# Where two bias additions stand in the opening of a fused attention: the value bias products take the place of identity products

## The chip, the cores and the metric

The kernel runs on the 8 cores of one Trainium2 chip. The time is the device time of the slowest core in microseconds (us). Each core has five engines with instruction streams of their own: TensorE (PE in the rows; PEld are its weight loads), VectorE (DVE), ScalarE (ACT), GpSimd (POOL) and SyncE (SP, which here only issues transfers). They meet in semaphores: an instruction waits until a counter that another engine raises has reached a value.

## The reference

```
x = x + 0.5 * ffn(layernorm(x), ...)              # experts, top 8 of 64, and a shared one
x = x + attention(layernorm(x), qkv_w, qkv_b, out_w, out_b)
x = x + 0.5 * ffn(layernorm(x), ...)

attention: qkv = x @ qkv_w + qkv_b                # 16 heads of 64, sequence of 1024, batch of 4
           q, k = rope(q), rope(k)
           p = softmax(q k^T / 8)
           return (p v) @ out_w + out_b
```

All of it is in float32. A row of the softmax sums to one, so the bias of the values passes through it unchanged: it adds the one row `v_bias @ out_w` to every token. The kernel uses that. It keeps the bias out of the values and adds two rows to its own part of `x`: `out_b`, and `v_bias @ out_w`.

## The kernel before

Two cores share one of the four sequences; each has 512 query tokens of its own (four tiles of 128) and all 1024 keys. One program holds three stages: the first expert stage, the attention, the second expert stage. The stages are separate blocks with a barrier between them, so what the attention saves moves everything behind it.

The attention works in 8 units of two heads. A unit has 8 steps, one for each block of 128 keys, so the main loop has 64 steps, counted by `g`; an opening of nine steps, g = -9 to -1, stands before it. TensorE takes the main loop in double steps (g and g+1). In a double step it makes

- a score maximum's two products, `max_scores` (L1291), for the next unit, before the scores and again behind them. VectorE reduces each (`pair_max`, L1117), and `max_ps` is one buffer: TensorE waits until the reduction before has read it;
- two blocks of scores, `scores` (L1334 to L1342), which ScalarE turns into exponentials (`exps`, L987) four buffers deep;
- two blocks of values, `values` (L1354), for the two steps before these, into `o_ps`;
- now and then a projection of queries or keys, `project` (L1234 to L1236), for the unit after the next. Such an "item" goes on through ScalarE (`raw_rows`, L974), four transfers of SyncE that exchange rows (`swap`, L848), GpSimd (`sin_term`, L894), VectorE (`cos_term` L1096, `add_terms` L1103), ScalarE (`high_part`, L965) and VectorE (`low_part`, L1111). An item is written (unit, number), for instance (2, 0).

The order on each engine is written out by hand: each engine loops over g and asks what is due at this step, by tables such as `ITEM_AT` and `BIAS_AT`. Each engine works strictly in that order.

The change touches these pieces. `widen` (ScalarE, L1009) spreads the value bias over 128 columns. `value_bias` (TensorE, L1275) multiplies it with the output weights, in 8 products of 128x128 that add up in the first 128 columns of `o_ps`; it stands at the end of the double step g = 0, 1 (`BIAS_AT` = 1). `add_bias` (VectorE) adds `out_b` (L1069) and then the products' row (L1071) to `x_sb`; it stands at g = 2. `values(0)` overwrites `o_ps`, so it waits for `bias_done`, which the second addition sets (L1349). In `turn_max(0)`, at g = -1, TensorE waits for the maxima of unit 0, and `keep_busy` (L97) multiplies the identity 7 times into `o_ps` ahead of that wait; their result is not used.

Of the kernel before, what the change touches and what calls it, by code (L numbers as in the profile page):

```python
# [24 lines left out]
TILES_ALL, TILES_OWN = SEQ // P, OWN // P  # L25
# [62 lines left out]
        evacuate(g)  # L88


WARM_FIRST, WARM_LOGITS, WARM_ATTENTION, WARM_SCORES = (17, 8), (8, 0), 22, 7


def keep_busy(nc, bank, ident, n):
# [566 lines left out]
DIMS = HEADS * HD  # L661

OUT_FROM, EARLY_OUT = KB * (UNITS - 1), UNITS - 2
BIAS_AT = 1
EXCHANGED = UNITS

MINE = [slice(0, HD), slice(HD, 2 * HD)]
# [20 lines left out]
def attention_stage(nc, sem_of, name, x_sb, arena, early_in, ident, dram, rden_dram):  # L688

    with ExitStack() as ctx:  # L690
# [239 lines left out]
        @block.scalar  # L930
        def _(act):
            def split_high(U):
                act.wait_ge(w_in[U % 2], 16 * (U // 2 + U % 2))

                wait(act, proj_done, ITEMS * (U - 1))
                nc.scalar.activation(w_hi[:, U % 2, :], w_raw[:, U % 2, :], ACT.Copy).then_inc(w_half, 1)

            act.wait_ge(early_in, EARLY_LOADS)
            nc.scalar.activation(w_hi[:, 0, :], w0_raw, ACT.Copy).then_inc(w_half, 1)
            nc.scalar.activation(we_hi, we_raw, ACT.Copy).then_inc(w_half, 1)  # L940
            act.wait_ge(var_ready, 1)
            nc.scalar.activation(stat[:, 2, :], stat[:, 0, :], ACT.Sqrt).then_inc(std_ready, 1)
            nc.scalar.activation(wv_hi[:], wv_raw, ACT.Copy).then_inc(wv_half, 1)
            for g in range(KH):
                act.wait_ge(xt_done, g + 1)
                nc.scalar.activation(x_hi[:, half_cols(g)], max_ps[:, g, :], ACT.Copy).then_inc(xt_hi, 1)

            nc.scalar.activation(warm[:], stat[:, 0, 0:1], ACT.Exp)
            split_high(1)

            def high_part(U, j):
                kind, half = ITEM[j]
                q, cols = ITEMS * U + j, half_cols(half)
                act.wait_ge(add_done, q + 1)
                if U == 1 and kind == "k":

                    act.wait_ge(v_done, V_GROUPS)
                if kind == "q":
                    wait(act, st_done, KB * (U - Q_RING + 1))
                    dst = q_hi[U % Q_RING]  # L960
                else:
                    wait(act, st_done, KB * (U - 2) + (half + 1) * KB // KH)
                    dst = k_hi[U % 2]
                src = item_ps[j] if U == 0 else turned[:]
                nc.scalar.activation(dst[:, cols], src, ACT.Copy).then_inc(hi_done, 1)  # L965

            def raw_rows(U, j):

                q = ITEMS * U + j
                act.wait_ge(proj_done, q + 1)  # L970

                wait(act, add_done, q - 1)
                bias = qk_bias[:, U, int(ITEM[j][0] == "q"):int(ITEM[j][0] == "q") + 1]
                nc.scalar.activation(t[:, swaps(q) % 2, 0, :], proj_ps(U), ACT.Identity, bias=bias).then_inc(raw_done, 1)  # L974

            def values_out(v):

                n, half = divmod(v, 2)
                act.wait_ge(v_done, v + 1)
                nc.scalar.activation(vp[:, n, half_cols(half)], v_ps[v % V_BANKS], ACT.Copy).then_inc(v_act, 1)  # L980

            def exps(g):
                act.wait_ge(st_done, g + 1)
                if g >= RING:
                    act.wait_ge(pv_done, g - RING + 1)
                    wait_read(act, *main_at(g - RING))
                nc.scalar.activation(p[:, g % RING, :, :], st[g % 2][:], ACT.Exp, scale=HD ** -0.5).then_inc(exp_done, 1)  # L987

            def row(U):

                act.wait_ge(fin_done, U + 1)
                wait(act, st_done, KB * (U - 1))
                nc.scalar.activation(neg_row[U % 2][:], row_ps, ACT.Copy).then_inc(row_done, 1)

            def out_copy(U):
                act.wait_ge(pv_done, KB * (U + 1))

                wait(act, norm_done, U - 1)
                nc.scalar.activation(oc[:, U % 2, :], o_ps[:], ACT.Copy).then_inc(o_copied, 1)

            def den_copy(U):
                act.wait_ge(den_done, U + 1)

                wait(act, den_turned, 2 * 16 * U)
                nc.scalar.activation(den[:], den_ps, ACT.Copy).then_inc(den_copied, 1)

            def widen():
                act.wait_ge(const_in, 16 * 2)
                nc.scalar.activation(v_wide, v_bias[:].unsqueeze(2).broadcast_to([P, UNITS, P]), ACT.Copy).then_inc(wide_done, 1)  # L1009

            for v in range(2):
                values_out(v)
            high_part(0, 0)
            for v in range(2, 4):
                values_out(v)
            high_part(0, 1)
            for v in range(4, V_BEFORE):
                values_out(v)
            for g in range(FIRST, LAST):
                if g == FIRST + 2:  # L1020
                    high_part(0, 2)
                if g == 0:
                    widen()
                if item_at(g - RAW_AFTER) is not None and (g < 0 or g % 2 == 0):
                    raw_rows(*item_at(g - RAW_AFTER))
                high = item_due(g, HIGH_AFTER)
                if high is not None and high[1] == 1:
                    high_part(*high)
                if main_at(g) is not None:
                    exps(g)  # L1030
                if back_at(g, DEN_COPY_AT) is not None:
                    den_copy(back_at(g, DEN_COPY_AT))
                for v in v_at(g):
                    values_out(v)
                if unit_at(g, TURN_AT) is not None:
                    row(unit_at(g, TURN_AT))
                if unit_at(g, COPY_AT) is not None:
                    out_copy(unit_at(g, COPY_AT))
                if high is not None and high[1] == 2:
                    high_part(*high)  # L1040
                if item_at(g - RAW_AFTER) is not None and g > 0 and g % 2 == 1:
                    raw_rows(*item_at(g - RAW_AFTER))
                if high is not None and high[1] == 0:
                    high_part(*high)
                if unit_at(g, SPLIT_HIGH_AT) is not None and unit_at(g, SPLIT_HIGH_AT) >= 2:
                    split_high(unit_at(g, SPLIT_HIGH_AT))

        @block.vector
        def _(dve):
# [12 lines left out]

            layernorm(dve, nc, x_sb[:], tmp, xn, stat, seq, var_ready, std_ready, xn_ready, x_low)

            def add_bias():

                dve.wait_ge(const_in, 16 * 2)
                own = x_sb[:, 0:TILES_OWN, :]
                seq(nc.vector.tensor_tensor(own, own, out_b[:].unsqueeze(1).broadcast_to([P, TILES_OWN, P]), ALU.add))  # L1069
                dve.wait_ge(vb_done, 1)  # L1070
                nc.vector.tensor_tensor(own, own, o_ps[:, 0:P].unsqueeze(1).broadcast_to([P, TILES_OWN, P]),  # L1071
                                        ALU.add).then_inc(bias_done, 1)
# [97 lines left out]
            for g in range(FIRST, LAST):  # L1170
# [7 lines left out]
                    low_part(*item_due(g, LOW_AFTER))  # L1178
                if item_due(g, COS_AFTER) is not None:
                    cos_term(*item_due(g, COS_AFTER))  # L1180
                if g == BIAS_AT + 1:
                    add_bias()
                if unit_at(g, FIRST_SUM) is not None:
                    first_sum(unit_at(g, FIRST_SUM))
                for at in LAST_DVE_SUMS:
# [26 lines left out]
        def _(pe):  # L1212
# [82 lines left out]
            def turn_max(U):  # L1295
                if U == 0:
                    pe.wait_ge(v_act, V_GROUPS - 1)
                    keep_busy(nc, o_ps, ident, WARM_SCORES)
                pe.wait_ge(neg_done, U + 1)
                if U == 0:  # L1300
                    pe.wait_ge(v_act, V_GROUPS)
                    pe.wait_ge(raw_done, ITEMS)
                else:
                    pe.wait_ge(exp_done, KB * U)
                for qt in range(QT):
                    last = nc.tensor.transpose(row_ps[:, qt * P:(qt + 1) * P], neg[:, qt, :], ident[:])
                last.then_inc(fin_done, 1)
# [98 lines left out]
            for g in range(0, KB * UNITS + 1, 2):  # L1406
# [20 lines left out]
                        values(step - 2)  # L1427

                for step in both:
                    if step == BIAS_AT:  # L1430
                        value_bias()
                    if unit_at(step, TURN_AT) is not None:
                        turn_max(unit_at(step, TURN_AT))
                    if item_at(step) is not None and not ahead:
                        project(*item_at(step))
                    if 0 <= step - OUT_FROM < EARLY_OUT:
                        output(step - OUT_FROM)
# [96 lines left out]
```

## Time and profile before

| | us |
|---|---|
| time, median of 3 runs | 499.28 (499.21 to 499.98) |
| time of the profiled execution | 496.81 |
| its span, first to last instruction, slowest core (core 5) | 495.0 |
| spans of the 8 cores | 491.4 to 495.0 |
| attention stage on core 5 | about 170 to 402 |
| PE busy in the span | 459.2 (93%) |
| DVE / ACT / POOL busy | 357.2 (72%) / 288.3 (58%) / 273.6 (55%) |

The profile is one execution. Its times count from the first instruction of the core shown. A row of a timeline is one instruction or several merged ones: start, duration, engine, line, what is written and read, count, and in brackets how long the engine had been idle and what ended that. An fp32 product counts as two. Matmuls overlap: the distance between two starts is their cost, not the duration. Two starts of 128x512 products lie 0.23 us apart. A waits row reads: who waited for whom, sum in us, how often, longest. A windows row has the stretch, and for each engine the busy time with the number of instructions, then the clock granted to TensorE as a share of the full one, and the DMA share.

### The profile page before, as it was taken

The numbers are of one execution on the slowest core, as the hardware profiler recorded it, in microseconds if no ns is written. First come the engines' busy times: TensorE is split into PE (matmuls) and PEld (weight loads), VectorE is DVE, ScalarE is ACT, GpSimd is POOL, SyncE is SP. The second block draws the span as 40 slices with busy tenths as digits, with TensorE's granted clock in tenths as the row PEclk, the third lists the DMA queues.
The fourth block names the chain that finished last, engine by engine and source line by source line (L and its number), as shares of the span: only waits on it lengthen the run. The fifth ranks groups of instructions, "written<-read, shape, count | busy, mean of one in ns | idle before, by whom it ended". The sixth has DMA issues, their size and how long they took to land. (4 is left out here: it accounts for less than half of the span.)

```text
span 495.0 us, 7381 instructions; the slowest of 8 cores (491.4 to 495.0 us)
## 1 busy us (share of the span) xinstructions
PE 459.2 (93%) x2324; PEld 313.1 (63%) x2324; DVE 357.2 (72%) x601; ACT 288.3 (58%) x473; POOL 273.6 (55%) x199
## 2 busy tenths in 40 slices
PE   3998999999999889789999999999999987999996
PEld 3876778888887666554444545444445556778874
DVE  4588887777777587887878888778851376487663
ACT  2696666666665565536556556555644338877763
POOL 1428876666664421247685958676774101387663
PEclk9999999999999999999999999999999999999999
DMA  5208556676437011112122212111200117396510
GB/s 155 92 1 185 160 154 173 173 175 171 129 107 230 13 17 37 38 27 48 38 45 60 53 45 51 47 45 43 44 1 23 23 31 232 72 286 175 134 44 21
DMA packets 30646, 44.53 MB, mean 90 GB/s; under 512 B 9168, under 2 KB 20560, under 8 KB 30480
## 3 DMA queue, kind: packets, MB, share of 16 engines
q1 hardware_dynamic: 30608, 44.06, 34.6%
q8 instruction: 19, 0.31, 0.3%
q14 instruction: 19, 0.16, 0.1%
HBM read 37.83 MB, written 0.68 MB: 78 GB/s over the span
## 5 line engine op out<-in xcount | busy, mean ns | idle before, releaser
L303 POOL TENSOR_TENSOR ffn_h_lo<-ffn_h,ffn_h_hi 128x512 fp32r<-128x512 f32 x60 | 78.0, 1300 | 51.2 <-ACT ffn_h_hi L367 51.2
L1117 DVE TENSOR_REDUCE attn_mx<-attn_max 128x2 f32<-128x1024 f32 x60 | 73.1, 1219 | 21.8 <-PE attn_max L1291 21.6
L987 ACT ACTIVATE arena<-attn_st 128x1024 f32<-128x1024 f32 x64 | 62.9, 1026 | 29.8 <-PE attn_st L1342 29.3
L530 PE MATMUL ffn_bank<-ffn_x_hi,ffn_w_hi 128*128 128x512 f32 x192 | 76.5, 399 | 1.8 <-ACT arena L383 1.5
L905 POOL TENSOR_TENSOR arena<-arena 128x1024 f32<-128x1024 f32 x29 | 73.1, 2520 | 7.3 <-ACT arena L987 5.2
L531 PE MATMUL ffn_bank<-ffn_x_hi,w_lo 128*128 128x512 f32 x192 | 76.0, 396 | 0.0
L532 PE MATMUL ffn_bank<-ffn_x_lo,ffn_w_hi 128*128 128x512 f32 x192 | 75.1, 391 | 0.0
L451 DVE TENSOR_TENSOR ffn_sgc<-ffn_bank,ffn_cw_wide 128x512 f32<-128x512 f32 x72 | 49.7, 690 | 34.5 <-ACT ffn_bank L393 33.9
L367 ACT ACTIVATE ffn_h_hi<-ffn_h 128x512 fp32r<-128x512 f32 x96 | 60.3, 628 | 16.7 <-DVE ffn_h L454 15.1
L393 ACT ACTIVATE ffn_bank<-ffn_bank 128x512 f32<-128x512 f32 x72 | 41.9, 582 | 45.3 <-PE ffn_bank L532 44.9
L1354 PE MATMUL attn_o_ps<-arena,attn_vp 128*64 128x512 f32 x256 | 61.8, 603 | 1.2 <-DVE x_sb L1071 1.2
L454 DVE TENSOR_TENSOR ffn_h<-ffn_sgc,ffn_bank 128x512 f32<-128x512 f32 x80 | 54.9, 687 | 2.7
L894 POOL TENSOR_TENSOR arena<-arena 128x512 f32<-128x512 f32 x21 | 27.5, 1312 | 44.5 <-DMA arena<-arena 44.5
L530 PEld LDWEIGHTS ffn_bank<-ffn_x_hi,ffn_w_hi 128*128 128x128 f32 x192 | 36.1, 188 | 11.6 <-issue 2.9
L532 PEld LDWEIGHTS ffn_bank<-ffn_x_lo,ffn_w_hi 128*128 128x128 f32 x192 | 36.5, 190 | 8.6
L530 PE MATMUL ffn_bank<-ffn_h_hi,ffn_w_hi 128*128 128x512 f32 x96 | 38.7, 403 | 3.1 <-POOL ffn_h_lo L303 1.7
L531 PEld LDWEIGHTS ffn_bank<-ffn_x_hi,w_lo 128*128 128x128 f32 x192 | 36.1, 188 | 7.6
L285 POOL TENSOR_TENSOR w_lo<-ffn_raw,ffn_w_hi 128x384 fp32r<-128x384 f32 x32 | 33.6, 1058 | 12.0 <-ACT ffn_w_hi L337 12.0
L296 POOL TENSOR_TENSOR arena<-arena 128x512 f32<-128x512 f32 x19 | 25.4, 1342 | 23.1 <-DVE ffn_tmp L503 22.9
L531 PE MATMUL ffn_bank<-ffn_h_hi,w_lo 128*128 128x512 f32 x96 | 38.0, 396 | 0.0
L532 PE MATMUL ffn_bank<-ffn_h_lo,ffn_w_hi 128*128 128x512 f32 x96 | 37.6, 391 | 0.0
L1354 PEld LDWEIGHTS attn_o_ps<-arena,attn_vp 128*64 128x64 f32 x256 | 15.9, 136 | 31.3 <-issue 22.1
(216 smaller groups left out, 855.8 us busy)
## 6 DMA issues: line engine op xcount, KB each, us to landing
ffn_cw_wide<-routing SPq DMA_DIRECT2D x72, 256.0 KB, 4.3
ffn_raw<-in_w_pairs SPq DMA_DIRECT2D x64, 192.0 KB, 6.2
arena<-arena SPq DMA_DIRECT2D x84, 64.0 KB, 2.0
attn_rden<-softmax_sums SPq DMA_DIRECT2D x14, 128.0 KB, 3.0
arena<-in_rope SPq DMA_DIRECT2D x1, 1024.0 KB, 7.9
attn_w_raw<-in_w_kq SPq DMA_DIRECT2D x7, 128.0 KB, 3.0
x_sb<-in_x SPq DMA_DIRECT2D x2, 256.0 KB, 4.0
arena<-in_w_v SPq DMA_DIRECT2D x1, 512.0 KB, 8.7
```

What stands on the lines that cost most here:

```text
L303: nc.gpsimd.tensor_tensor(h_lo[:, i % H_RING, :], src, h_hi[:, i % H_RING, :].bitcast(F32), ALU.subtract).then_inc(lo_done, 1)
L367: nc.scalar.activation(h_hi[:, i % H_RING, :], src, ACT.Copy).then_inc(hi_done, 1)
L393: nc.scalar.activation(dst, gate_ps[k % 2][:], ACT.Silu).then_inc(silu_done, 1)
L451: nc.vector.tensor_tensor(sgc[:, b, :], silu, factor, ALU.mult).then_inc(t_done, 1)
L454: nc.vector.tensor_tensor(h[:, i % H_RING, :], sgc[:, b, :], up_ps[b][:], ALU.mult).then_inc(h_done, 1)
L530: nc.tensor.matmul(out, hi, mov_hi, start=first, stop=False, **kw)
L531: nc.tensor.matmul(out, lo, mov_hi, start=False, stop=False, **kw)
L532: return nc.tensor.matmul(out, hi, mov_lo, start=False, stop=last, **kw)
L905: nc.gpsimd.tensor_tensor(acc_p[:], acc_p[:], slot(U, kb), ALU.add).then_inc(sum_pool, 1)
L987: nc.scalar.activation(p[:, g % RING, :, :], st[g % 2][:], ACT.Exp, scale=HD ** -0.5).then_inc(exp_done, 1)
L1117: nc.vector.tensor_reduce(mx[:, qt, :, kh], max_out(U, n)[:], AX.X, ALU.max).then_inc(max_read, 1)
L1354: last = nc.tensor.matmul(o_ps[i * HD:(i + 1) * HD, :], vp[:, kb, at:at + HD], p[:, g % RING, i, :], start=(kb == 0), stop=(kb == KB - 1))
```

## The change

TensorE makes the value bias products in `turn_max(0)`, in the place of the 7 identity products. ScalarE widens the bias ahead of the opening's steps, after its second `high_part`. `add_bias` is taken apart: VectorE adds `out_b` at g = -5 and the products' row at g = 0. `values(0)` still waits for that second addition.

```
-BIAS_AT = 1
+OUT_BIAS_AT, VALUE_BIAS_AT = -5, 0
 ...
@@ ScalarE
+            widen()
             for g in range(FIRST, LAST):
 ...
-                if g == 0:
-                    widen()
@@ VectorE
-            def add_bias():
+            own = x_sb[:, 0:TILES_OWN, :]
+            def add_out_bias():
                 dve.wait_ge(const_in, 16 * 2)
                 seq(nc.vector.tensor_tensor(own, own, out_b[:].unsqueeze(1).broadcast_to([P, TILES_OWN, P]), ALU.add))
+            def add_value_bias():
                 dve.wait_ge(vb_done, 1)
                 nc.vector.tensor_tensor(own, own, o_ps[:, 0:P].unsqueeze(1).broadcast_to([P, TILES_OWN, P]),
                                         ALU.add).then_inc(bias_done, 1)
 ...
-                if g == BIAS_AT + 1:
-                    add_bias()
+                if g == OUT_BIAS_AT:
+                    add_out_bias()
+                if g == VALUE_BIAS_AT:
+                    add_value_bias()
@@ TensorE, turn_max
                 if U == 0:
                     pe.wait_ge(v_act, V_GROUPS - 1)
-                    keep_busy(nc, o_ps, ident, WARM_SCORES)
+                    value_bias()
@@ TensorE, main loop
                 for step in both:
-                    if step == BIAS_AT:
-                        value_bias()
```

TensorE before, at g = -1 (`turn_max(0)`) and then at the border of the first and the second double step; `attn_oc` is the widened bias, `arena` under it the output weights, `attn_o_ps` the bank:

```order
L97 MATMUL attn_o_ps<-ident 128x128 [waits attn_v_act]
L97 MATMUL attn_o_ps<-ident 128x128 x6
L1306 MATMUL attn_st<-ident,attn_neg 128x128 [waits attn_raw_done,attn_v_act,attn_neg_done]
...
L1236 MATMUL attn_st<-attn_x_lo,attn_w_hi 128x512
L1275 MATMUL attn_o_ps<-arena,attn_oc 128x128 [waits attn_wide_done]
L1275 MATMUL attn_o_ps<-arena,attn_oc 128x128 x7
L1291 MATMUL attn_max<-attn_k_hi,attn_q_hi 128x512 [waits attn_max_read]
```

TensorE now, in the same two places:

```order
L1280 MATMUL attn_o_ps<-arena,attn_oc 128x128 [waits attn_wide_done,attn_v_act]
L1280 MATMUL attn_o_ps<-arena,attn_oc 128x128 x7
L1311 MATMUL attn_st<-ident,attn_neg 128x128 [waits attn_raw_done,attn_v_act,attn_neg_done]
...
L1241 MATMUL attn_st<-attn_x_lo,attn_w_hi 128x512
L1296 MATMUL attn_max<-attn_k_hi,attn_q_hi 128x512 [waits attn_max_read]
```

Eight products stand where seven did, and nothing stands between the projection of item (2, 0) and the maximum of the second double step.

VectorE before, from g = 0 to g = 2 (`attn_mx` are the maxima, `attn_turned` an item, `attn_acc_d` the first sum of exponentials):

```order
L1096 TENSOR_TENSOR attn_turned<-arena 128x512 [waits attn_lo_done,attn_hi_done,attn_raw_done]
L1117 TENSOR_REDUCE attn_mx<-attn_max 128x2 [waits attn_neg_done,attn_max_done]
L1103 TENSOR_TENSOR attn_turned<-attn_turned,arena 128x512 [waits attn_sin_done,attn_cos_done]
L1117 TENSOR_REDUCE attn_mx<-attn_max 128x2 [waits attn_neg_done,attn_max_done]
L1111 TENSOR_TENSOR attn_k_lo<-attn_turned,attn_k_hi 128x512 [waits attn_hi_done]
L1069 TENSOR_TENSOR x_sb<-x_sb,attn_out_b 128x512 [waits attn_const_in]
L1071 TENSOR_TENSOR x_sb<-x_sb,attn_o_ps 128x512 [waits attn_vb_done,attn_dve_seq]
L1132 TENSOR_TENSOR attn_acc_d<-arena 128x1024 [waits attn_exp_done]
```

VectorE now, the same stretch:

```order
L1099 TENSOR_TENSOR attn_turned<-arena 128x512 [waits attn_lo_done,attn_hi_done,attn_raw_done]
L1074 TENSOR_TENSOR x_sb<-x_sb,attn_o_ps 128x512 [waits attn_vb_done]
L1120 TENSOR_REDUCE attn_mx<-attn_max 128x2 [waits attn_neg_done,attn_max_done]
L1106 TENSOR_TENSOR attn_turned<-attn_turned,arena 128x512 [waits attn_sin_done,attn_cos_done]
L1120 TENSOR_REDUCE attn_mx<-attn_max 128x2 [waits attn_neg_done,attn_max_done]
L1114 TENSOR_TENSOR attn_k_lo<-attn_turned,attn_k_hi 128x512 [waits attn_hi_done]
L1135 TENSOR_TENSOR attn_acc_d<-arena 128x1024 [waits attn_exp_done]
```

The addition of the products' row now stands in front of the maximum of g = 1 and of the item's sum behind it; no addition stands between the item's low part and the first sum.

## Rows read from the trace of the kernel before

**Rows 1.** Windows of core 5: the opening with the first double steps, then the loop.
```profile
200.00:225.00 25.00, 19.51 (x124) 13.14 (x125) 21.02 (x23) 12.43 (x18) 6.94 (x5) 1.00 0.14 35
225.00:250.00 25.00, 24.73 (x142) 12.21 (x139) 19.92 (x21) 14.03 (x19) 17.93 (x11) 1.00 0.17 40
```

**Rows 2.** Timeline of PE, core 5: start us, us, engine line op out<-in xcount [idle before].
```profile
203.33 1.72 PE L97 MATMUL attn_o_ps<-ident 128*128 128x128 f32 x14
205.15 0.66 PE L1306 MATMUL attn_st<-ident,attn_neg 128*128 128x128 f32 x4
...
211.91 1.95 PE L1275 MATMUL attn_o_ps<-arena,attn_oc 128*128 128x128 f32 x16
213.78 0.50 PE L1291 MATMUL attn_max<-attn_k_hi,attn_q_hi 64*128 64x512 f32 x2
214.12 0.39 PE L1334 MATMUL attn_st<-attn_q_hi,attn_k_hi 64*128 64x512 f32 x2
...
215.05 0.40 PE L1334 MATMUL attn_st<-attn_q_hi,attn_k_hi 64*128 64x512 f32 x2
...
217.61 1.94 PE L1354 MATMUL attn_o_ps<-arena,attn_vp 128*64 128x512 f32 x8 [1.24 <-DVE x_sb L1071]
...
220.68 0.50 PE L1291 MATMUL attn_max<-attn_k_hi,attn_q_hi 64*128 64x512 f32 x2 [0.23 <-DVE attn_mx L1117]
...
224.20 0.50 PE L1291 MATMUL attn_max<-attn_k_hi,attn_q_hi 64*128 64x512 f32 x2 [1.16 <-DVE attn_mx L1117]
...
231.77 0.66 PE L1306 MATMUL attn_st<-ident,attn_neg 128*128 128x128 f32 x4
```

**Rows 3.** Timeline of DVE, core 5.
```profile
196.96 0.70 DVE L1103 TENSOR_TENSOR attn_turned<-attn_turned,arena 128x512 f32<-128x512 f32 x1 [2.69 <-POOL arena L894]
...
209.25 0.69 DVE L1096 TENSOR_TENSOR attn_turned<-arena 128x512 f32<-128x512 f32 x1
210.21 1.22 DVE L1117 TENSOR_REDUCE attn_mx<-attn_max 128x2 f32<-128x1024 f32 x1 [0.27 <-PE attn_max L1291]
211.35 0.69 DVE L1103 TENSOR_TENSOR attn_turned<-attn_turned,arena 128x512 f32<-128x512 f32 x1
214.32 1.23 DVE L1117 TENSOR_REDUCE attn_mx<-attn_max 128x2 f32<-128x1024 f32 x1 [2.29 <-PE attn_max L1291]
...
216.06 0.68 DVE L1069 TENSOR_TENSOR x_sb<-x_sb,attn_out_b 128x512 f32<-128x512 f32 x1
216.78 0.69 DVE L1071 TENSOR_TENSOR x_sb<-x_sb,attn_o_ps 128x512 f32<-128x512 f32 x1
217.38 2.10 DVE L1132 TENSOR_TENSOR attn_acc_d<-arena 128x1024 f32<-128x1024 f32 x1
...
220.54 1.74 DVE L1096 TENSOR_TENSOR attn_turned<-arena 128x512 f32<-128x512 f32 x1
222.32 0.70 DVE L1103 TENSOR_TENSOR attn_turned<-attn_turned,arena 128x512 f32<-128x512 f32 x1
```

**Rows 4.** Timeline of ACT, core 5.
```profile
187.95 0.60 ACT L980 ACTIVATE attn_vp<-attn_o_ps 128x512 f32<-128x512 f32 x1 [3.18 <-PE attn_o_ps L1269]
...
206.34 1.05 ACT L1009 ACTIVATE attn_oc<-attn_v_bias 128x1024 f32<-128x1024 f32 x1
...
212.57 0.68 ACT L974 ACTIVATE arena<-attn_st,attn_qk_bias 128x512 f32<-128x512 f32 x1
```

**Rows 5.** Timeline of POOL, core 5.
```profile
217.14 1.27 POOL L894 TENSOR_TENSOR arena<-arena 128x512 f32<-128x512 f32 x1 [2.78 <-DMA arena<-arena]
218.37 3.36 POOL L902 TENSOR_TENSOR arena<-arena 128x1024 f32<-128x1024 f32 x1
...
225.94 1.27 POOL L894 TENSOR_TENSOR arena<-arena 128x512 f32<-128x512 f32 x1 [4.21 <-DMA arena<-arena]
```

**Rows 6.** Waits of PE from 225 to 250 us, core 5.
```profile
PE attn_st L1334 <- ACT arena L974: 0.3, 1, 0.3
```

**Rows 7.** Windows of core 4.
```profile
205.00:210.00 5.00, 4.15 (x20) 2.92 (x20) 2.58 (x4) 1.97 (x3) 1.01 (x1) 0.66 0.02 7
```

More of the change, by code:

```diff
@@ L88, in layernorm @@
         evacuate(g)
-WARM_FIRST, WARM_LOGITS, WARM_ATTENTION, WARM_SCORES = (17, 8), (8, 0), 22, 7
+WARM_FIRST, WARM_LOGITS, WARM_ATTENTION = (17, 8), (8, 0), 22
 def keep_busy(nc, bank, ident, n):
@@ L1063, in _ @@
             layernorm(dve, nc, x_sb[:], tmp, xn, stat, seq, var_ready, std_ready, xn_ready, x_low)
-            def add_bias():
+            own = x_sb[:, 0:TILES_OWN, :]
+            def add_out_bias():
                 dve.wait_ge(const_in, 16 * 2)
-                own = x_sb[:, 0:TILES_OWN, :]
                 seq(nc.vector.tensor_tensor(own, own, out_b[:].unsqueeze(1).broadcast_to([P, TILES_OWN, P]), ALU.add))
+            def add_value_bias():
                 dve.wait_ge(vb_done, 1)
```

## The prediction, on record before the changed kernel ran

> **What bounds the kernel now.** I began with the windows of the slowest core. From 225 us on TensorE is busy 24.73 of 25 us; from 200 to 225 it is busy only 19.51 [rows 1]. So in the loop TensorE is the bound, and the stretch with the first double steps holds 5.5 us in which it does not work. The waits of TensorE in the loop confirm it: in 25 us there is one, of 0.3 us [rows 6]. A time won in the first double steps and carried into the dense loop should therefore reach the end: what follows is tied to TensorE's own order, and the second expert stage starts from a barrier.
>
> Then the timeline of TensorE [rows 2]. The reader is to see three things. At 203.33 the identity products start and run for 1.72 us, until the maxima of unit 0 are ready (L1306, 205.15). At 211.91 the eight value bias products start, and the next instruction starts at 213.78: 1.87 us in which TensorE does what nobody waits for but the addition. And at 217.61 `values(0)` starts after 1.24 us of idleness, released by the second addition (L1071) on VectorE. VectorE's timeline [rows 3] says why that addition is late: it idles 2.29 us until 214.32, because TensorE makes the maximum's products only after the bias products (L1291 at 213.78), and then works through maximum, low part and both additions. The two losses are one chain.
>
> **The change part by part.**
>
> *Identity products out, value bias products in, at g = -1.* 14 half products go and 16 come. 16 took 1.87 us from start to start (213.78 - 211.91) [rows 2], so they end their stretch at 203.33 + 1.87 = 205.20, where L1306 started at 205.15. Cost 0.05 us; between 0 (if the maxima stay the later of the two) and 0.23 us (two halves more at 1.87 / 16 = 0.117 us, uncovered). I take 0.05.
>
> *The widening on ScalarE.* 1.05 us [rows 4] go from 206.34, where ScalarE waits for scores afterwards anyway, into the 3.18 us of idleness that end at 187.95 [rows 4]. Cost 0: cover 3.18 against 1.05. Uncovered it would cost 1.05 us of ScalarE's copies, which TensorE's value products wait for. TensorE's new wait on it is met some 17 us ahead.
>
> *The addition of `out_b` at g = -5.* 0.68 us go into VectorE's idleness of 2.69 us before 196.96 [rows 3]. Cost 0, and the same 0.68 at most if the item's partner on GpSimd came sooner.
>
> *The addition of the products' row at g = 0.* It goes behind L1096 (209.25) and ahead of the maximum that starts at 210.21 [rows 3]. VectorE's pitch for such an addition is 217.38 - 216.78 = 0.60 us and the same for L1096 (0.69 us with overlap). With the shift of 0.05 from above: L1096 209.30, the addition 209.91, the maximum 210.51 instead of 210.21, the item's sum (L1103) 211.64 instead of 211.35. ScalarE's L974 followed that sum by 212.57 - 211.35 = 1.22 us (the high part lies between) and took 0.68 [rows 4]; it now starts at 212.86 and ends at 213.54. This is the new wait: the scores of g = 3 write into the bank that L974 reads.
>
> *The value bias products out of the first double step.* TensorE is through with the projection at 211.96. The maximum's products follow at once; the buffer is free when the maximum before is read, 210.51 + 1.22 = 211.73. Scores of g = 2 start at 212.30 (0.34 later, as 214.12 - 213.78). Scores of g = 3 would start at 213.23 (0.93 later, as 215.05 - 214.12) and wait for L974 until 213.60: 0.37 us of new idleness. They take 0.93, the next maximum's products 0.33, and `values(0)` starts at 214.86. Its addition ended at 210.6, so the wait of 1.24 us is gone whole. Against 217.61 that is 2.75 us earlier: -1.87 - 1.24 + 0.05 + 0.37 = -2.69, the rest is rounding and the start after a wait.
>
> *What VectorE makes of it.* Its maximum of g = 2 starts at 212.42 instead of 214.32; low part at 213.55; then no additions; the first sum at 214.16 instead of 217.38. At its 2.10 us [rows 3] it ends at 216.3, the next maximum at 217.5. TensorE wants that one at 214.86 + 1.87 + 0.80 = 217.53 (values, then a projection). So the 0.23 us wait at 220.68 [rows 2] goes too: 3.15 us earlier.
>
> *The item (2, 0) is what is late next.* It is not earlier: its L974 ends 0.3 us later than before, its transfers take as long (GpSimd started 217.14 - 213.25 = 3.89 us behind it [rows 4, 5]), GpSimd starts at 217.43 and ends at 218.7. VectorE's sum for it, which stood far behind at 222.32 [rows 3], now waits for GpSimd and starts at 218.75. The maximum behind it ends at 218.75 + 0.61 + 1.22 = 220.6, and TensorE, through with two blocks of scores at 217.53 + 0.33 + 1.86 = 219.72, waits 0.9 us, where it waited 1.16 before at 224.20 [rows 2]. The item (2, 1) comes with TensorE: its projection ended at 217.61 + 1.87 + 0.80 = 220.28 and GpSimd had it at 225.94 [rows 2, 5], 5.66 us later. Counted from 217.53 GpSimd starts at 223.19 and ends at 224.47, and VectorE's last maximum of unit 2 ends at 224.47 + 0.61 + 1.23 = 226.3. TensorE gets to it at 226.0 and waits 0.4. At the next unit's turn (L1306, 231.77 [rows 2]) it is at 228.6: 3.2 us earlier. From there both kernels have the same pattern.
>
> Where GpSimd works beside it, VectorE's L1096 took 1.74 us at 220.54 instead of 0.69 at 209.25 [rows 3, 5]. The GPSIMD Engine Reference of the Trainium skill (Specifications) says that GpSimd shares its SBUF interfaces with VectorE where an instruction of VectorE has two SBUF inputs; the rows agree. With each such stretch kept (the first sum at 2.10, two L1096 at 1.74) the same working gives 2.95 us, without them, and with the first item's 3.89 us for the second one's transfers too, 3.6. I take 3.2.
>
> The sum against the profiled execution: 496.81 - 3.2 = 493.6. The median of the runs is 499.28, which gives **496.1 us**.
>
> **Rivals.**
>
> *A, only the products are saved* (1.9 us, 497.4). The wait on the addition is not ended but handed on: the new wait for L974 is 1.6 us and not 0.37, because the addition in front of the maximum delays more than its 0.60 (VectorE, ScalarE and the bank in a row, each with its latency). For it: this chain did not decide before, so its slack is read off only one execution. Against it: every link has its row.
>
> *B, more* (3.7 us, 495.6). The waits behind unit 2's items do not come, as GpSimd's earlier sums leave it free. For it: at the maximum that started at 224.20 the working stands at 224.20 - 220.62 = 3.58 already. Against it: three transfers that are not earlier.
>
> *C, the items eat it* (0 to 0.9 us, 498.9). The 0.3 us in which scores wait for L974 in the loop [rows 6] show that items are near the path in each unit. If unit 2's items set the pace, the gain ends there. Against it: VectorE's sum of (2, 0) lay 3.9 us behind GpSimd's part (217.14 + 1.27 to 222.32 [rows 3, 5]).
>
> *D, slower: the clock.* In the same stretch core 4 was granted 0.66 of the clock from 205 to 210 [rows 7], behind the idleness at L1291, that is 5 x 0.34 = 1.7 us of full work lost, and the other cores kept 1.00. Fewer products in the first double steps and 0.37 and 0.9 us of waits near each other could bring such falls to the slowest core. One fall leaves 1.5 us of the gain, two nothing (499.5), three make it 501.2: it decides from two. Against it: new and removed waits are of the same length, and TensorE is denser as a whole.
>
> That the change doesn't do what its name says: the value addition does not leave the first double step, it stands at g = 0. I have costed that.
>
> **How the numbers follow.** Forecast 0.54 (own range 495.6 to 496.5, from the two bounds 3.6 and 2.95), A 0.16, B 0.15, C 0.09, D 0.06. What a measurement can tell from no change is 0.2%, 1.0 us. The forecast, A and B are faster by more: 0.85. C lies within: 0.09, and D where it stops at two falls: 0.01; D beyond that is slower: 0.05. The range from 495.3 to 497.8 takes in the forecast, A and B.
>
> **What would show it.** The profile of the changed kernel should have no idleness released by x_sb at L1359; a wait of about 0.4 us of the scores (L1339) for L974 in the first double steps; L1311 1.87 us behind the start of the products, where L1306 stood 1.82 behind; no idleness at the maximum of g = 4, where 0.23 us stood; a wait for GpSimd of the sum of item (2, 0) on VectorE; and from `values(0)` to the turn of unit 1 the distance 13.7 us, against 231.77 - 217.61 = 14.16. From the identity's place to that turn: 28.44 us before, 25.2 now. The forecast is wrong if that last distance is over 26.5 or under 24.7, or if it holds and later waits for L974 grow unit by unit.

## The result and the profile after

The changed kernel takes 496.72 us (median of 13 runs, lowest 494.76) against 499.16 us for the kernel before on the same chip (13 runs). The ratio is 0.9954, interval 0.9933 to 0.9975: by the ratio 2.3 us faster. The forecast was 496.1 us with a gain of 3.2 us. The direction holds, and the time lies in the wide range of 495.3 to 497.8 us. It lies outside the forecast's own range, 495.6 to 496.5 us or a gain of 2.95 to 3.6 us: 0.9 us of the gain are missing. The ratio is over the runs in which neither die (four of the eight cores) was slowed as a whole.

The profiled execution of the changed kernel took 494.76 us. Its slowest core has a span of 493.0 us, and the rows below are from core 5, as before, with 492.9 us. Its windows, to be read against [rows 1]:

```profile
200.00:225.00 25.00, 21.86 (x134) 13.29 (x132) 19.92 (x24) 13.10 (x19) 8.76 (x7) 1.00 0.16 40
225.00:250.00 25.00, 23.80 (x137) 12.06 (x139) 19.75 (x23) 15.08 (x21) 18.42 (x11) 1.00 0.17 40
```

TensorE is busy 21.86 of 25 us where it was 19.51, and only 23.80 behind that, where it was 24.73: the stretch with the first double steps got denser, and idleness stands past 225 us. The timeline of TensorE shows where, to be read against [rows 2]:

```profile
201.95 1.95 PE L1280 MATMUL attn_o_ps<-arena,attn_oc 128*128 128x128 f32 x16
203.84 0.66 PE L1311 MATMUL attn_st<-ident,attn_neg 128*128 128x128 f32 x4
...
212.32 0.50 PE L1339 MATMUL attn_st<-attn_q_hi,attn_k_hi 64*128 64x512 f32 x2 [0.19 <-ACT arena L974]
...
213.69 1.94 PE L1359 MATMUL attn_o_ps<-arena,attn_vp 128*64 128x512 f32 x8
...
216.44 0.50 PE L1296 MATMUL attn_max<-attn_k_hi,attn_q_hi 64*128 64x512 f32 x2
...
219.32 0.50 PE L1296 MATMUL attn_max<-attn_k_hi,attn_q_hi 64*128 64x512 f32 x2 [0.52 <-DVE attn_mx L1120]
...
225.79 0.50 PE L1296 MATMUL attn_max<-attn_k_hi,attn_q_hi 64*128 64x512 f32 x2 [0.92 <-DVE attn_mx L1120]
226.22 1.94 PE L1359 MATMUL attn_o_ps<-arena,attn_vp 128*64 128x512 f32 x8
228.09 0.66 PE L1311 MATMUL attn_st<-ident,attn_neg 128*128 128x128 f32 x4
```

This kernel's products start at 201.95 and the identity products before started at 203.33, so 1.38 us are added wherever a time of here is set beside one of before or of the forecast. The wait of `values(0)` for the addition (1.24 us) is gone; the new wait for L974 is 0.19 us. `values(0)` comes 11.74 us behind the products instead of 14.28 us. The last wait, 0.92 us for the maximum at 225.79, stands where 0.4 us were forecast. What that maximum waited for is on VectorE:

```profile
212.97 1.41 DVE L1135 TENSOR_TENSOR attn_acc_d<-arena 128x1024 f32<-128x1024 f32 x1
...
217.45 0.70 DVE L1106 TENSOR_TENSOR attn_turned<-attn_turned,arena 128x512 f32<-128x512 f32 x1 [1.33 <-POOL arena L894]
...
223.83 0.70 DVE L1106 TENSOR_TENSOR attn_turned<-attn_turned,arena 128x512 f32<-128x512 f32 x1 [2.00 <-POOL arena L894]
224.43 1.21 DVE L1120 TENSOR_REDUCE attn_mx<-attn_max 128x2 f32<-128x1024 f32 x1
```

VectorE idles 2.00 us for GpSimd's part of item (2, 1). GpSimd in turn waits for that item's transfers:

```profile
216.05 1.29 POOL L894 TENSOR_TENSOR arena<-arena 128x512 f32<-128x512 f32 x1 [2.75 <-DMA arena<-arena]
217.30 2.39 POOL L902 TENSOR_TENSOR arena<-arena 128x1024 f32<-128x1024 f32 x1
222.43 1.30 POOL L894 TENSOR_TENSOR arena<-arena 128x512 f32<-128x512 f32 x1 [2.74 <-DMA arena<-arena]
```

And SyncE issued the four transfers of (2, 0) and of (2, 1) in the same 1.8 us each:

```profile
213.99 0.57 SPq L849 DMA_DIRECT2D arena<-arena  x1
217.27 0.51 SPq L848 DMA_DIRECT2D arena<-arena  x1
217.82 0.58 SPq L849 DMA_DIRECT2D arena<-arena  x1
218.43 0.57 SPq L848 DMA_DIRECT2D arena<-arena  x1
219.05 0.58 SPq L849 DMA_DIRECT2D arena<-arena  x1
```

From the start of the last issue to GpSimd's start it is 216.05 - 213.99 = 2.06 us for (2, 0) and 222.43 - 219.05 = 3.38 us for (2, 1). I call this distance the landing of the item. Between issue and landing of (2, 1) the transfers have company. The transfer view of the microsecond from 220 to 221 has one row of another queue:

```profile
q8 instruction: 1, 0.02, 6.2%
```

It is a load of instructions: one packet of 0.02 MB; the page counts 19 in the span of this core, 0.31 MB in all. On the eight cores the landing of (2, 1) is 3.23 to 4.06 us, and each has such a packet 1.1 to 1.3 us behind the start of the last issue.

What the load does to the four transfers can be read from their packets. On core 5 the load's packet runs from 220.33 to 221.32 us. The transfers' own packets start one after another until 220.75 us. Then the view from 220.76 to 221.30 us shows none that starts, and the row of their queue (q1) in the view from 221.30 to 221.70 us shows the last three:

```profile
DMA packets 0, 0.00 MB, mean 0 GB/s; under 512 B 0, under 2 KB 0, under 8 KB 0
q1 hardware_dynamic: 3, 0.00, 6.3%
```

It is so on all eight cores: two packets of 2048 bytes and one of 4 bytes are left over, the first of them starts within 0.02 us of the load's end, and GpSimd starts 1.05 to 1.24 us behind that end. The packet of the load lasts 0.88 to 1.61 us, and the landing is long where it is long (4.06 us for 1.61 us, 3.24 us for 0.88 us). That the three wait because they share one DMA engine with the load is the likely reason; which engine carries a packet the trace doesn't tell.

Before, core 5 had the packet earlier within the item, between 222 and 223 us, and there it shows in an issue. SyncE before, the middle two of the four:

```profile
221.75 0.58 SPq L849 DMA_DIRECT2D arena<-arena  x1
222.37 1.47 SPq L848 DMA_DIRECT2D arena<-arena  x1
```

1.47 us instead of 0.58 us; on the eight cores of before that third issue took 1.35 to 1.91 us and ended 0.27 to 0.39 us behind the end of the load's packet, and the landing then took 2.05 to 2.08 us.

### The profile page after: what moved, and what is told of

Same layout as the page of the kernel before. It is cut to its first block and busy times, and to the rows that moved or that the text cites. A ratio compares the mean times of both kernels' runs of the same rounds, so it can differ in the third digit from the quotient of the medians.

```text
span 493.0 us, 7353 instructions; the slowest of 8 cores (490.3 to 493.0 us)
## 1 busy us (share of the span) xinstructions
PE 460.4 (93%) x2310; PEld 313.7 (64%) x2310; DVE 353.9 (72%) x601; ACT 288.0 (58%) x473; POOL 272.9 (55%) x199
## 5 line engine op out<-in xcount | busy, mean ns | idle before, releaser
L894 POOL TENSOR_TENSOR arena<-arena 128x512 f32<-128x512 f32 x21 | 27.6, 1314 | 43.5 <-DMA arena<-arena 43.4
```

## The experiments

All runs are compared by four marks, in us behind the start of the products (or of the identity products) at g = -1: `values(0)`, the turn of unit 1 and of unit 2 (L1311), and the first product of the second expert stage ("end"). Marks are medians over the cores whose granted clock was 1.00 in the 15 us behind the start. "Landing" is that of item (2, 1), over those cores too.

| kernel | values(0) | turn 1 | turn 2 | end | landing | ratio to before (interval) |
|---|---|---|---|---|---|---|
| before | 14.29 | 28.61 | 51.99 | 199.50 | 2.05 to 2.08, an issue 1.35 to 1.91 | 1 |
| changed | 11.71 | 26.26 | 49.60 | 197.16 | 3.23 to 4.06 | 0.9954 (0.9933 to 0.9975) |
| products_only | 12.52 | 27.05 | 50.39 | 198.33 | 3.00 to 3.65 | 0.9987 (0.9959 to 1.0014) |
| additions_only | 13.57 | 27.39 | 50.72 | 198.51 | 2.05 to 2.75, an issue 1.06 to 1.85 | one run, 497.46 us |
| value_add_early | 11.43 | 26.16 | 49.49 | 198.11 | 3.35 to 3.89 | 0.9947 (0.9915 to 0.9979) |
| fill_waits | 11.67 | 25.69 | 49.11 | 196.37 | 2.05 to 2.86, an issue 1.14 to 1.92 | 0.9943 (0.9913 to 0.9972) |
| fill_less | 11.66 | 24.89 | 48.12 | 196.59 | 2.04 to 2.08 | 0.9908 (0.9875 to 0.9941), from three runs |
| less_early | 11.42 | 24.66 | 47.87 | 195.37 | 2.05 to 2.07 | 0.9939 (0.9911 to 0.9968) |
| before_less | 14.29 | 28.44 | 51.65 | 199.68 | 2.04 to 2.89, an issue 1.23 to 1.67 | 1.0017 (0.9995 to 1.0038) |

The turn of unit 1 gained 28.61 - 26.26 = 2.35 us and the end 2.34: the gain is fixed by the turn of unit 1 and kept. That the two agree so closely is partly chance, as in the other rows they differ by up to 1.1 us (`value_add_early`: 2.45 and 1.39 us). So the question is what happens between `values(0)`, which gained 2.58 us, and that turn.

**The two halves of the change.** First the products alone, both additions where they stood:

```
-OUT_BIAS_AT, VALUE_BIAS_AT = -5, 0
+OUT_BIAS_AT, VALUE_BIAS_AT = 2, 2
```

> The changed kernel with both additions back at g = 2, so that only the products and the widening have moved. Theory 1 (products and additions are one chain, and each part brings its own share): VectorE's maximum of g = 2 is no longer kept back, so values(0) starts about 2.1 us earlier than before and not 2.8 to 2.9, with some 0.6 us of idleness on the second addition left. From the start of the products to the turn of unit 1 (27.6 to 28.4 us before, 26.1 in the changed kernel): 26.8. Theory 2 (behind the first double steps the items of unit 2 decide, and the place of the additions is worth nothing): 26.1 as in the changed kernel, since item (2, 0) is not delayed by an addition at g = 0 here. Time: 0.9955 (theory 2) or 0.997 (theory 1) of before.

`values(0)` gains 14.29 - 12.52 = 1.77 us, the turn 1.56 us, and the whole time shows no difference that its interval can tell. That is the first theory (27.05 us where it has 26.8 and the second 26.1), with a longer wait than it had: 2.1 us of gain at `values(0)` and some 0.6 us of idleness were expected. (The 27.6 to 28.4 us that the expectation gives for the kernel before are 28.4 to 28.8 us.) TensorE on core 1 waits for the second addition, 1.04 us:

```profile
215.29 1.94 PE L1359 MATMUL attn_o_ps<-arena,attn_vp 128*64 128x512 f32 x8 [1.04 <-DVE x_sb L1074]
```

Then, in the kernel before, `out_b` alone moved to g = -5; products and the products' row stay:

```
-                if g == BIAS_AT + 1:
-                    add_bias()
+                if g == -5:
+                    add_out()
+                if g == BIAS_AT + 1:
+                    add_value()
```

> The kernel before with only the addition of out_b moved, to g = -5; the products and the addition of their row stay. The wait of values(0) for the second addition, 1.24 us, shrinks by that addition's 0.72 us of VectorE's time to 0.5: values(0) at 13.6 instead of 14.3 after the products. At the turn of unit 1 0.7 us if the load of instructions doesn't take part of it: 27.8 to 28.0.

The gain of `values(0)` is 14.29 - 13.57 = 0.72 us, the length of one addition. The turn came at 27.39 us, earlier than the 27.8 to 28.0 expected: it gained 1.22 us, more than `values(0)` did. VectorE on core 0 gives the likely reason:

```profile
213.10 0.68 DVE L1073 TENSOR_TENSOR x_sb<-x_sb,attn_o_ps 128x512 f32<-128x512 f32 x1
213.69 1.22 DVE L1134 TENSOR_TENSOR attn_acc_d<-arena 128x1024 f32<-128x1024 f32 x1
214.83 1.22 DVE L1119 TENSOR_REDUCE attn_mx<-attn_max 128x2 f32<-128x1024 f32 x1
```

The first sum took 1.22 us, where it took 2.10 us [rows 3]. GpSimd is at work beside it here too, from 214.16 us on, but the sum now starts ahead of it. The sum keeps its time, and GpSimd's L894 takes 1.88 us instead of 1.27. In the kernel before GpSimd started first (217.14 against 217.38 us), and it was the sum that got longer. All eight cores of both kernels show this: sums of 1.22 us with L894 of 1.85 to 1.89 us here, sums of 2.08 to 2.17 us with L894 of 1.26 to 1.27 us before. So a start 0.7 us earlier can be worth more than 0.7 us; that this makes up the whole 1.22 us isn't shown. The two halves gain 1.56 + 1.22 = 2.78 us at the turn and together 2.35 us, so something takes from the sum.

**Does the chain in front of `values(0)` still set the turn?** The products' row one step further ahead, at g = -1, before the chain of the maximum and L974:

```
-OUT_BIAS_AT, VALUE_BIAS_AT = -5, 0
+OUT_BIAS_AT, VALUE_BIAS_AT = -5, -1
```

> The changed kernel with the addition of the products' row one step earlier, at g = -1, where VectorE idles 0.59 us for the maximum's products. Theory 1: the wait of the scores for L974 (0.19 us) goes, item (2, 0) is 0.3 us earlier and all behind it: distance from the products to the turn of unit 1 shorter by 0.3 us than the changed kernel's 26.1, ratio 0.9948. Theory 2 (the transfers of item (2, 1), held by an instruction load, decide): the first part is earlier by 0.2 to 0.3, but the turn by less than 0.1 as the load falls where it falls.

`values(0)` comes 0.28 us earlier (11.71 to 11.43), the median turn only 0.10 us (26.26 to 26.16; six cores, as the other two of this profile had a lower clock). Core by core the 0.28 us are not lost. On the seven cores of the changed kernel with full clock the turn is `values(0)` plus the core's own landing plus 11.02 to 11.07 us; on core 5 that is 11.74 + 3.38 + 11.02 = 26.14 us. On the six cores here the same working leaves 11.02 to 11.07 us. The landings differ: their median is 3.67 us here and 3.40 us there, because the load lasted longer (0.95 to 1.45 us on these six). So the turn hangs on both, the chain ahead of `values(0)` and the item's landing, each with its full length. The theory by which the turn moves less than 0.1 us had the median nearly right and the reason wrong.

**Move the instruction load.** If it is the load, it must move with the number of instructions ahead of it. The attention stage begins with 22 identity products (L1218), long before this stretch; six fewer change nothing else in it:

```
-WARM_FIRST, WARM_LOGITS, WARM_ATTENTION = (17, 8), (8, 0), 22
+WARM_FIRST, WARM_LOGITS, WARM_ATTENTION = (17, 8), (8, 0), 16
```

> The changed kernel with 16 identity products instead of 22 ahead of the attention's first transposes. TensorE waits there anyway, and its instruction stream is 6 products (12 half products, each with a weight load) shorter ahead of the loop. Theory L (a load of instructions on queue 8, tied to the place in TensorE's stream, holds the transfers of item (2, 1) by 1.3 us and costs 0.6 to 0.9 us): the load comes about 2 us later, behind these transfers; last issue to GpSimd's start is 2.07 us for item (2, 1) where it is 3.4, and the turn of unit 1 comes 0.6 us sooner, 25.5 after the products. Theory T (the transfers are slow for a reason of their own): item (2, 1) stays at 3.4, the distance at 26.1.

`values(0)` stays (11.66), and the turn comes at 24.89 us on all eight cores (24.87 to 24.97), 1.37 us earlier, where 0.6 us were expected. The landing is 2.04 to 2.08 us everywhere, and the load is elsewhere: on core 5 between 227 and 228 us, after GpSimd has started. GpSimd and then VectorE on core 5, with the same last issue (219.03):

```profile
221.10 1.28 POOL L894 TENSOR_TENSOR arena<-arena 128x512 f32<-128x512 f32 x1 [1.43 <-DMA arena<-arena]
```

```profile
222.48 0.70 DVE L1106 TENSOR_TENSOR attn_turned<-attn_turned,arena 128x512 f32<-128x512 f32 x1 [0.67 <-POOL arena L894]
```

and TensorE, whose last maximum and unit's turn have no idleness ahead of them:

```profile
224.70 0.40 PE L1296 MATMUL attn_max<-attn_k_hi,attn_q_hi 64*128 64x512 f32 x2
225.03 1.94 PE L1359 MATMUL attn_o_ps<-arena,attn_vp 128*64 128x512 f32 x8
226.89 0.66 PE L1311 MATMUL attn_st<-ident,attn_neg 128*128 128x128 f32 x4
```

The other direction: five identity products more, in `max_scores` ahead of the second maximum of unit 1, where TensorE idles 1.32 us anyway (L1296, at 206.25), into columns of the bank that nobody reads. The setting stands ahead of `swap`, whose two lines are L849 and L850 in this kernel:

```
+                    if (U, n) == (1, 1):
+                        for _ in range(FILL_MAX):        # 5
+                            nc.tensor.matmul(o_ps[:, P:2 * P], ident[:], ident[:], start=True, stop=True)
```

> The changed kernel with 5 identity products more in the 1.32 us in which TensorE waits for the maximum of g = -1. They lengthen TensorE's stream and cover the wait. Theory L: the load comes about 1.7 us earlier and falls into the issue of item (2, 1)'s transfers, one of which takes 1.3 us or more instead of 0.58 (as in the kernel before); distance from the products to the turn of unit 1 about 26.1 again, or 0.3 more. Theory T: nothing moves. Clock rival: if the falls of the granted clock at this place come from the idleness, there are none here on any core between the products and 10 us behind them.

Work was added in the stretch and the turn still came earlier (25.69 us, a median of 25.39 to 26.11), where 26.1 us or more were expected. The added instructions move the load the other way, to 0.9 to 1.9 us behind the first issue, into the issues. No core had a lowered clock in the 15 us, but in the changed kernel it was one of eight and in its repeat none, so this doesn't tell whether idleness brings such falls. SyncE of core 6:

```profile
219.04 1.89 SPq L849 DMA_DIRECT2D arena<-arena  x1
220.97 0.59 SPq L850 DMA_DIRECT2D arena<-arena  x1
```

An issue of 1.89 us, then a landing of 2.06 us: the same picture as before the change. Stretching an issue costs 0.5 to 1.3 us, holding the landing 1.2 to 2.0 us in the changed kernel.

**Is it only the six products?** The kernel before with the same 16:

> The kernel before with 16 identity products instead of 22 ahead of the attention's first transposes, and nothing else. If the load of instructions costs only where item (2, 1) is on the path (theory L), this gains nothing: in the kernel before that item has 3.9 us of slack behind it. Distance from the identity products to the turn of unit 1 28.5 +- 0.2, ratio 0.999 to 1.001. If the fewer identity products bring something by themselves (less heat, a better clock, a shorter opening), it gains part of the 0.5% by which the changed kernel with 16 stands ahead of the one with 22.

No gain: turn 28.44 instead of 28.61 us, end 199.68, ratio 1.0017. Six identity products fewer are worth nothing by themselves. The load is still among the issues here (1.23 to 1.67 us), so this run doesn't show the kernel before without one, but its cores show what the load costs there: with the issue anywhere from 1.23 to 1.67 us the turns lie between 28.40 and 28.49, and in the kernel before itself 28.43 to 28.45 us go with 1.35 to 1.47 us and 28.61 to 28.77 with 1.75 to 1.91. Up to about 1.7 us the item has slack, beyond it the load costs at most 0.3 us. (The slack is thus about 1.1 us and not the 3.9 us of the expectation, which were read for item (2, 0).) The same load is cheap before and dear behind the change, because the change made the item late next.

**Once the load is away,** the changes ahead of `values(0)` can be priced. Three kernels with 16 identity products: the products' row at g = -1,

> The changed kernel with 16 identity products and the addition of the products' row at g = -1. With the load out of the way (theory L), the 0.3 us that this addition costs item (2, 0) should now reach the turn of unit 1: 24.89 becomes 24.6 after the products, values(0) 11.4 instead of 11.66. With the load in the way the same edit brought 0.1. Ratio 0.990.

both additions back at g = 2,

> 16 identity products, the products moved, both additions at g = 2. It tells what the additions' place is worth once the load holds no transfers: values(0) at 12.5 as in the run of the products alone with 22, and at the turn of unit 1 25.6 to 25.8 after the products, that is 0.8 behind the changed kernel with 16. If the additions were worth nothing at the turn: 24.9.

and both additions left out, with the wait of `values(0)` for them, so the two bias rows are missing from the output:

> 16 identity products, the products moved, and both additions of biases left out (the output lacks both biases). The bound for every place of the additions: values(0) at 11.4 and the turn of unit 1 at 24.6 if the addition at g = -1 is free, and 0.2 less again if it is not.

The turns are 24.66, 25.61 and 24.65 us, against 24.89 us for `fill_less`. So the products alone are worth 28.61 - 25.61 = 3.00 us, taking the additions out of g = 2 another 0.72, the step from g = 0 to g = -1 another 0.23 us, and there they cost no more than if they didn't exist. That last step is to be read off TensorE: on core 5 of `less_early` the scores at g = 3 start 0.36 us behind the product before them, with no wait for L974 named, and 0.59 us behind it in the changed kernel (211.73 to 212.32).

```profile
212.02 0.40 PE L1347 MATMUL attn_st<-attn_neg_row,attn_one_row 64*128 64x512 f32 x2
212.38 0.49 PE L1339 MATMUL attn_st<-attn_q_hi,attn_k_hi 64*128 64x512 f32 x2
```

In the whole time `less_early` gave 0.9939, less than the 0.990 I expected; `less_products` and `less_no_additions` were run once each (497.6 and 497.18 us) and tell by their marks alone.

**Once more, together.** The changed kernel and the two best beside each other:

> The changed kernel again, beside the two that follow, so that the three times come from the same runs of the kernel before. Ratio 0.9954 +- 0.001; last issue to GpSimd's start of item (2, 1) 3.2 to 4.0 us.

> 16 identity products instead of 22 in the changed kernel, again. By the distances (turn of unit 1 at 24.89 against 26.26, the end of the attention 0.6 us nearer) the ratio should be 0.993 to 0.994; the first measurement, 0.9908, had half of its runs left out as disturbed and is too good by the traces.

> The same with the addition of the products' row at g = -1, again. By the distances (24.66, the end of the attention 1.8 us nearer than in the changed kernel) the ratio should be 0.9915 to 0.9935, ahead of the changed kernel by 0.2 to 0.4%.

The changed kernel: 0.9959 (0.9943 to 0.9976), median 497.23 us, turn 26.18 us. Seven of its cores have landings of 3.28 to 3.90 us and turns from 26.02 to 26.64 us. The eighth is an experiment that nobody set up: on core 1 the load starts at 222.05 us, when GpSimd has just started (222.03), and all is short:

```profile
222.03 1.28 POOL L894 TENSOR_TENSOR arena<-arena 128x512 f32<-128x512 f32 x1 [1.43 <-DMA arena<-arena]
```

The last issue was at 219.97, the landing 2.06 us, and the turn of unit 1 came at 24.88 us, the value of `fill_less` with the program unchanged. Over the cores of the changed kernel and its repeat with a clock of 1.00 the turn is within 0.3 us of 24.87 + (landing - 2.06): 26.04 by that for 3.23 (measured 26.00), 26.87 for 4.06 (measured 26.77).

`fill_less_again`: 0.9938 (0.9919 to 0.9958), turn 24.88, end 195.66 against 196.54 us of the changed kernel. `less_early_again`: 0.9919 (0.9888 to 0.9949), turn 24.65, end 195.96 us. In the marks they are 1.3 and 1.5 us better than the changed kernel at the turn, but only 0.9 and 0.6 us at the end; where the rest goes no run shows. In whole times the intervals touch that of the changed kernel, so against it the last microsecond isn't settled. Against the kernel before, `less_early` is faster by some 0.7% (0.9939 and 0.9919), about 3.5 us.

## Why the prediction was right, and where it wasn't

- *The bound, and that the gain is carried.* Right for this change: 2.35 us at the turn of unit 1, 2.34 at the end. In the other runs up to 1.1 us of a gain at the turn are missing at the end.
- *16 half products for 14: 0.05 us.* Right: L1311 stands 1.89 us behind the start of the products, L1306 stood 1.82 behind.
- *Widening and `out_b` at no cost.* Nothing in the timelines speaks against it; the additions were priced by leaving both out: 0.01 us (24.66 - 24.65) with the products' row at g = -1, 0.24 us (24.89 - 24.65) with it at g = 0. The widening was not left out in any run.
- *The addition at g = 0 and the new wait for L974: 0.37 us.* The place is right, the size 0.19 us. `values(0)` came at 215.07 on the clock of before (forecast 214.86): 2.54 us gained on core 5 and not 2.75.
- *No wait at the maximum of g = 4.* Right: none at 216.44.
- *VectorE's sum of (2, 0) waits for GpSimd, and TensorE then waits 0.9 us.* It waits (1.33 us), and TensorE 0.52 us; the maximum comes at 220.70 on the clock of before where 220.62 was forecast. The first sum took 1.41 us and not the 2.10 of [rows 3], and `cos_term` 0.68 us at 215.44, since GpSimd idles from 213.30 to 216.05, and here its work fell between them. GpSimd's own L902 went from 3.36 us [rows 5] to 2.39. This is the case that the GPSIMD Engine Reference of the Trainium skill (Specifications) describes, shared SBUF interfaces; the trace agrees in both directions.
- *Item (2, 1): 5.66 us from the end of its projection to GpSimd.* **This is the step that failed.** On core 5 it took 6.07 us (from 213.69 + 1.87 + 0.80 = 216.36 to 222.43), 0.41 us too long. With the 0.21 us above this puts GpSimd at 223.81 on the clock of before instead of 223.19. The last maximum then came at 227.17 instead of 226.4 and the turn at 229.47 instead of 228.6: 0.87 us missing, 0.41 of it from this item, 0.21 from `values(0)`, the rest small gaps behind waits. Over the cores the landing is 3.23 to 4.06 us, and the median of the turn is 26.26 and not 25.27.
- *The signs.* From `values(0)` to the turn core 5 took 14.40 us, longer than before (14.16) and not the 13.7 of the forecast. From the products to the turn it took 26.14 us where 25.2 were forecast, still inside the bounds of 24.7 and 26.5 that it gave itself.

What lies behind that 5.66: I took it from [rows 5] as the length of a way, and it was a way with an accident in it. One of its issues took 1.47 us instead of 0.58. Without a load the way is 5.66 - 0.89 = 4.77 us, and `fill_less` measures it: 221.10 - (213.65 + 2.67) = 4.78 us. In the changed kernel a load falls on it too, but behind the last issue, where it costs 1.3 us on core 5 and up to 2.0. An issue of 1.47 us in a column of 0.58 stood in the trace to be seen; I had read SyncE's queue only for order and sum.

That the forecast came as near as 0.9 us is partly luck. The 5.66 us held 0.89 us of one accident, and so stood in for most of the 1.3 us of another that the prediction knew nothing of. With the clean 4.77 us the same working has no wait of 0.4 us at the last maximum, which makes 3.6 us, and it would have missed by 1.3.

The rivals. **A** (1.9 us, the wait for L974 grows to 1.6) falls: 0.19. Its price, 1.9, is not far from what the products alone did while the load held the item (1.56), but for another reason. **B** (3.7 us, no wait behind unit 2's items) is what the program does once the load is elsewhere: 28.61 - 24.89 = 3.72 us, on eight cores of `fill_less` and on one core of the repeat of the changed kernel. Of that 0.17 us is what the load cost the kernel before (28.61 to 28.44). Of its waits behind unit 2's items the last one is gone in `fill_less`, the one for item (2, 1). The other, for item (2, 0), is still there: 0.52 us at 219.30 on core 5. **C** (the items eat it) has the right place: of 3.72 us an item ate 1.37, not 2.3 or more. **D** (the clock) falls: one core of eight had a lowered clock in these 15 us (0.89) before (core 4) and one after (core 0), none in the repeat.

## What to carry to other kernels

A duration from another place of the trace is a term only if its parts are the usual ones: look down the column of issues and landings for the one that is longer than its neighbours, and ask what comes with it. When an edit shifts work against a stream of instruction loads, the gain has a lottery in it of a size with the gain itself; a handful of idle products added or dropped far ahead moves the load, and tells a real bound from an unlucky place. Price a change by marks within the execution, core by core, when the whole time moves by less than its interval.

## What the runs showed of the hardware

- A load of instructions (0.02 MB in one packet of 0.88 to 1.62 us, 19 in the span, on core 5 of the changed kernel near 197, 220, 242, 265 and 289 us) holds transfers of another queue until it is over. If it falls among SyncE's issues, one of them takes 1.06 to 1.92 us instead of 0.58 and ends 0.25 to 0.39 us behind the load. If it falls 0.5 to 1.4 us behind the start of the last issue, the last packets of the four transfers of 64 KB start only at its end, and they land 0.9 to 2.0 us late. Close to the start of the last issue (from 0.24 us ahead of it to 0.12 us behind) it does both, with an issue of 1.14 to 1.42 us and a landing of 2.63 to 2.89 us. If it falls when GpSimd has started, nothing. The Trainium skill (Runtime: NRT & Kernel Launch, Instruction fetch mechanics) says that the sequencers fetch their programs themselves, in blocks of 16 KiB, and that crossing a block is mostly hidden. The size agrees (0.31 MB in 19 packets); hidden it isn't here: the cost falls on the transfers of another engine.
- That the packet is TensorE's is concluded from its moving when only TensorE's identity products were added or dropped. That it holds their packets is shown by the packets' starts; that it does so on a DMA engine that both use is concluded from that. Why it also stretches an issue no run shows.
- GpSimd and VectorE slow each other where they meet, and the one that starts second pays: the first sum takes 1.22 us alone and also when GpSimd starts behind it, 1.41 when GpSimd is still at work in its first 0.3 us, 2.10 when GpSimd started first. GpSimd's 128x512 operation takes 1.27 us when it is first and 1.88 when it is second, its 128x1024 operation 2.39 alone and 3.36 when it starts during that sum.
